# VectorE's order in a transformer block of MoE, attention and MoE: low weight parts moved to the gate products, statistics and latents reordered

## What was changed

Low parts of e11, e00, e01 and wa are made among the gate products instead of some among the downs; wb stays among the downs. ScalarE's high part of wa moves along, which the new layout of xh_1 and xl_1 allows: each tile's two parts now stand side by side, so that wa's place is free after half the tiles and wb's after all. In attention's prologue the statistics of the first sequence come ahead of the last low part of the query weights, latents are copied and squared tile by tile, and vlat is written behind cq. The second sequence's statistics move from ahead of the first maxima to behind the first group's reciprocals (and GpSimd's power for them likewise).

```diff
@@ -187,10 +187,10 @@
         apart.close()
 
         turned = ExitStack()
-        xh_1 = sb("xh_1", [P, NT, KH, P], F32R, c=turned)
-        xl_1 = sb("xl_1", [P, NT, KH, P], F32R, c=turned)
+        xt_1 = sb("xt_1", [P, NT, 2, KH, P], F32R, c=turned)
         turned.close()
-        xh_all, xl_all = (xh_1, xh_2), (xl_1, xl_2)
+        xh_all = (xt_1[:, :, 0, :, :], xh_2[:, :, :, :])
+        xl_all = (xt_1[:, :, 1, :, :], xl_2[:, :, :, :])
         wea_h = sb("wea_h", [P, NE, HID], F32R)
         wea_l = sb("wea_l", [P, NE, HID], F32R)
         web_1 = sb("web_1", [P, NE, HID], F32R)
@@ -1004,9 +1004,9 @@
                     ready = {"gate": (sp_gs, 16), "up": (sp_gu, 16), "sd": (sp_sd, 48), "qa": (sp_qa, 16),
                              "wa": (sp_wa, 16), "wb": (sp_wb, 16)}
                     act.wait_ge(*(ready[name] if name in ready else (sp_we[name], 16)))
-                    if name == "wa":
-
-                        act.wait_ge(t_u, NT)
+                    if name in ("wa", "wb"):
+
+                        act.wait_ge(t_u, NT // 2 if name == "wa" else NT)
                     if name == "sd":
                         w = SHARED_CHUNKS[2][1]
                         copy(wsd_h[:, 0:2, :], wsd_raw[:, 0:2, :])
@@ -1071,13 +1071,13 @@
                 nc.scalar.preload_act_table(ACT.Silu)
                 for t in range(NT):
                     gated(t)
-                    if f == 0 and t % 2 and t // 2 < 6:
+                    if f == 0 and t % 2 and t // 2 < 7:
                         high_weights(HIGH[2 + t // 2])
                 n = DOWNS_FIRST[f]
                 for t in range(n):
                     high_hidden(t)
-                    if f == 0 and t in (2, 5):
-                        high_weights("wa" if t == 2 else "wb")
+                    if f == 0 and t == 2:
+                        high_weights("wb")
 
                 def high_rx(s):
                     act.wait_ge(t_rx, S0 + s + 1)
@@ -1133,18 +1133,19 @@
                         act.wait_ge(t_ax, 2 * b + j + 1)
                         copy(xh[j][:, :, :], B[6 + j][:, 0:HID].rearrange("p (k n) -> p k n", k=KH)).then_inc(a_ax, 1)
 
-                def copy_latents(b):
-                    for j in range(2):
+                def copy_latents(b, js=range(2)):
+                    for j in js:
                         act.wait_ge(t_qa, 2 * b + j + 1)
                         copy(qa[:, j, :], B[6 + j][:, 0:QA]).then_inc(a_qa, 1)
 
-                def mean_squares(b):
-                    act.wait_ge(a_qa, 2 * b + 2)
-                    for j in range(2):
+                def mean_squares(b, js=range(2)):
+                    act.wait_ge(a_qa, 2 * b + js[-1] + 1)
+                    for j in js:
                         for i, (a, w) in enumerate(((0, QLR), (QLR, KVL))):
                             last = fn(cq[:, j, :, :].rearrange("p k n -> p (k n)")[:, a:a + w], qa[:, j, a:a + w], ACT.Square, scale=float(w) ** -0.5,
                                       accum_out=ms[:, j, i:i + 1])
-                    last.then_inc(a_ms, 1)
+                    if 1 in js:
+                        last.then_inc(a_ms, 1)
 
                 def high_latents(b, par):
                     for j in range(2):
@@ -1216,8 +1217,9 @@
                 high_output_weights(0)
                 high_output_weights(1)
                 high_x(0)
-                copy_latents(0)
-                mean_squares(0)
+                for j in range(2):
+                    copy_latents(0, (j,))
+                    mean_squares(0, (j,))
                 high_output_weights(2)
                 high_output_weights(3)
                 high_latents(0, 0)
@@ -1500,8 +1502,8 @@
                         for i in (4, 7):
                             last = V.memset(B[i][96:P, 2 * P:3 * P], 0.0)
                         last.then_inc(v_zero, 1)
-                    if f == 0 and t in (8, 9, 10, 12):
-                        low_weights({8: "sd", 9: "e10", 10: "qa", 12: "e11"}[t])
+                    if f == 0 and t in (8, 9, 10, 11, 12, 13, 15):
+                        low_weights({8: "sd", 9: "e10", 10: "qa", 11: "e11", 12: "e00", 13: "e01", 15: "wa"}[t])
 
                 n = DOWNS_FIRST[f]
                 low_hidden(0)
@@ -1509,8 +1511,8 @@
                     if t + 1 < n:
                         low_hidden(t + 1)
                     add_down(t)
-                    if f == 0 and t in (1, 3, 5, 8):
-                        low_weights({1: "e00", 3: "e01", 5: "wa", 8: "wb"}[t])
+                    if f == 0 and t == 5:
+                        low_weights("wb")
 
                 def low_rx(s):
                     dve.wait_ge(a_rx, S0 + s + 1)
@@ -1630,9 +1632,10 @@
                         V.tensor_scalar(flat[:, 0:QLR], qa[:, j, 0:QLR], r0, None, ALU.mult)
                         V.tensor_scalar(flat[:, QLR:2 * P], qa[:, j, P:QLR], r0, None, ALU.mult)
                         V.tensor_scalar(flat[:, 2 * P:2 * P + KVL], qa[:, j, QLR:QLR + KVL], r1, None, ALU.mult)
-                        V.tensor_scalar(vlat[par][j][:, :], qa[:, j, QLR:QLR + KVL], r1, None, ALU.mult)
                     if 1 in js:
                         V.tensor_tensor(cq[:, :, 2, KVL:P], kr[:, :, 0, :], kr[:, :, 1, :], ALU.add).then_inc(v_cq, 1)
+                    for j in js:
+                        V.tensor_scalar(vlat[par][j][:, :], qa[:, j, QLR:QLR + KVL], rr[:, j, 1:2], None, ALU.mult)
 
                 def low_latents(b, par):
                     for j in range(2):
@@ -1704,15 +1707,15 @@
                 link.at(linked[0])
                 low_query_weights(0, 0)
                 low_query_weights(0, 1)
+                low_query_weights(1, 0)
                 combine(0, 0)
-                low_query_weights(1, 0)
-                low_query_weights(1, 1)
                 combine(0, 1)
                 dve.wait_ge(sp_keep, NKEEP * 16)
                 dve.wait_ge(v_c, TPS)
                 variances(0)
+                low_query_weights(1, 1)
+                normalise(0)
                 low_output_weights(0)
-                normalise(0)
                 low_output_weights(1)
                 low_x(0)
                 combine(0, 2)
@@ -1733,11 +1736,8 @@
                     for gi in range(NHG):
                         c = NHG * b + gi
                         end = last and gi == NHG - 1
-                        if not last:
-                            if gi == 0:
-                                if first:
-                                    dve.wait_ge(v_c, 2 * TPS)
-                                variances(b + 1)
+                        if gi == 0 and not last and not first:
+                            variances(b + 1)
                         for u in range(NUNIT):
                             maxima(c, u)
                             if u == 0 and gi == 1 and not last:
@@ -1753,6 +1753,9 @@
                         if not end:
                             rotate_queries(c + 1)
                         reciprocals(c, 2)
+                        if gi == 0 and first:
+                            dve.wait_ge(v_c, 2 * TPS)
+                            variances(b + 1)
                         if gi == 2 and not last:
                             rotate_key(b + 1)
                             latents(b + 1, 1 - par, (0,))
@@ -1881,9 +1884,8 @@
                 def sequence(b, par, first, last):
                     for gi in range(NHG):
                         c = NHG * b + gi
-                        if gi == 0:
-                            if not last:
-                                rstd_of(b + 1)
+                        if gi == 0 and not last and not first:
+                            rstd_of(b + 1)
                         probabilities(c, 0)
                         if gi == 2 and not last:
                             rms_of(b + 1)
```

## The computation

```python
x = x + 0.5 * ffn(layernorm(x), gate_w, shared_wg, shared_wu, shared_wd, exp_wg, exp_wu, exp_wd)
x = x + attn(layernorm(x), w_qa, q_a_ln_w, w_qb, w_kva, kv_a_ln_w, w_kvb, w_o)
x = x + 0.5 * ffn(layernorm(x), the same weights)

def ffn(x):                                   # 2048 tokens, 8 experts of 176, 2 of them for each token
    scores = sigmoid(x @ gate_w.T)
    w, idx = top_k(scores, 2);  w = w / (w.sum(-1) + 1e-20) * 2.5
    shared = silu(x @ shared_wg.T) * (x @ shared_wu.T) @ shared_wd.T        # hidden 352
    h = silu(einsum('td,efd->etf', x, exp_wg)) * einsum('td,efd->etf', x, exp_wu)
    routed = (w[..., None] * einsum('etf,edf->etd', h, exp_wd)[idx, tokens]).sum(1)
    return shared + routed

def attn(x):                                  # 16 heads, query latent 192, key latent 64, rope part 64
    q = rms_norm(x @ w_qa.T, q_a_ln_w) @ w_qb.T           # per head 128 + 64 (rope on the 64)
    ckv = x @ w_kva.T                                     # 64 latent + 64 rope key
    kv = rms_norm(ckv[..., :64], kv_a_ln_w) @ w_kvb.T     # per head 128 key + 128 value
    return softmax(causal(q_full @ k_full.T * 192 ** -0.5)) @ v  @ w_o.T
```

## Baseline

| | |
|---|---|
| time, median of 3 runs | 783.16 us (782.89 to 786.64) |
| profiled execution: its own time, its span | 784.36 us, 782.4 us |
| TensorE (PE) busy | 699.4 us, 89% |
| VectorE (DVE) busy | 558.0 us, 71% |
| ScalarE (ACT) busy | 448.6 us, 57% |
| GpSimd (POOL) busy | 359.2 us, 46% |
| granted TensorE clock, mean of the span | 0.968 of full speed |
| granted clock, 70 to 103 us (downs) | 1.00 in each stretch of 3 to 7 us |
| granted clock, 205 to 210 us and 230 to 235 us | 0.50 and 0.59 |

### Profiler output for the unedited kernel

How to read it: one execution, slowest core, us unless ns; L and a number is a source line. 1 busy time by engine, 2 the same in 40 slices (tenths; PEclk the granted TensorE clock), 3 DMA queues, 4 the chain that set the end, 5 groups by cost and what they waited for, 6 DMA issues and landing times.

```text
span 782.4 us, 17218 instructions
## 1 busy us (share of the span) xinstructions
PE 699.4 (89%) x4706; PEld 605.8 (77%) x4706; DVE 558.0 (71%) x1717; ACT 448.6 (57%) x1439; POOL 359.2 (46%) x476
## 2 busy tenths in 40 slices
PE   4999899999769879999999999999997897999991
PEld 2798789888658768778787878878885797999981
DVE  5876777775656867778797787878665854677755
ACT  5534346565337657677776777767675322566640
POOL 2466225455036745434434543543442564355545
PEclk9799999999889999999999999999999999899996
DMA  9533149972402100000000000000003342344437
GB/s 316 226 121 103 58 134 268 283 236 82 149 0 81 42 1 2 1 3 0 0 0 0 0 0 0 0 0 0 1 2 134 146 151 87 99 130 137 120 124 246
DMA packets 40837, 68.14 MB, mean 87 GB/s; under 512 B 10000, under 2 KB 27888, under 8 KB 39472
## 3 DMA queue, kind: packets, MB, share of 16 engines
q1 hardware_dynamic: 33952, 48.15, 20.2%
q0 software_dynamic: 6816, 19.15, 6.5%
HBM read 41.85 MB, written 28.63 MB: 90 GB/s over the span
## 4 chain that ended last, share of the span: by engine, by line
PE 42%; issue 24%; POOL 18%; DVE 10%; DMA 3%; ACT 2%; POOLq 0%; SPq 0%; DVEq 0%; ACTq 0%
PE B L463 10%; PE B L465 8%; PE B L464 8%; POOL prob L1866 8%; POOL xs_d L1804 4%; POOL qsb L1860 3%; PE B L890 2%; PE B L737 2%; PE B L859 2%; DVE nmax L1668 2%; DVE B L1667 1%; PE B L875 1%; DMA yg<-yt_d 1%; PE B L780 1%; PE B L779 1%
## 5 line engine op out<-in xcount | busy, mean ns | idle before, releaser
L1866 POOL TENSOR_TENSOR prob<-prob,rcp 128x512 f32<-128x512 f32 x96 | 98.8, 1040 | 150.7 <-DVE rcp L1673 150.7
L1174 ACT ACTIVATE prob<-B,nmax 128x128 f32<-128x128 f32 (+1 forms) x256 | 106.1, 431 | 34.2 <-DVE nmax L1668 34.2
L1823 POOL DMA_INDIRECT yt_d<-yb,dest x78 | 77.2, 990 | 89.1 <-ACT yb L1106 77.1
L1804 POOL DMA_INDIRECT xs_d<-xn,slot x64 | 66.0, 1031 | 50.7 <-issue 32.3
L1668 DVE TENSOR_REDUCE nmax<-B 128x2 f32<-128x512 f32 (+1 forms) x96 | 66.4, 692 | 3.3
L1273 DVE TENSOR_TENSOR qtl<-B,qth 128x512 fp32r<-128x512 f32 x32 | 22.1, 690 | 62.9 <-ACT qth L1164 62.9
L463 PE MATMUL B<-we_h,rxh 128*128 x156 | 59.1, 379 | 4.9 <-DVE rxl L1273 2.2
L890 PE MATMUL B<-ident,prob 128*128 128x128 f32 x384 | 57.7, 280 | 0.3 <-ACT pt L1182 0.3
L859 PE MATMUL B<-ident,qsb 128*128 128x128 f32 x256 | 40.3, 281 | 16.6 <-POOL qsb L1860 16.5
L1174 ACT ACTIVATION_READ_ACCUMULATOR prob<-B,nmax 128x1 f32 x256 | 55.0, 215 | 0.0
L1093 ACT ACTIVATE rsilu<-B 128x176 f32<-128x176 f32 x78 | 24.8, 317 | 52.0 <-PE B L465 52.0
(11 more groups left out here) (243 smaller groups left out, 2417.2 us busy)
## 6 DMA issues: line engine op xcount, KB each, us to landing
xs<-xs_d SPq DMA_DIRECT2D x78, 136.0 KB
yg<-yt_d SPq DMA_DIRECT2D x16, 256.0 KB, 4.6
we_raw<-in_we SPq DMA_DIRECT2D x4, 704.0 KB, 9.6
xs_d<-in_padrows SPq DMA_DIRECT2D x16, 136.0 KB, 2.9
keep_d<-web SPq DMA_DIRECT2D x8, 256.0 KB
yg_kv<-yt_d SPq DMA_DIRECT2D x8, 256.0 KB, 2.7
web<-keep_d SPq DMA_DIRECT2D x2, 1024.0 KB, 9.8
out<-x SPq DMA_DIRECT2D x16, 128.0 KB, 3.9
```

The lines of the kernel that those rows point to most:

```text
L1174: last = fn(prob[:, u, i * w:(i + 1) * w], B[u][:, i * w:(i + 1) * w], ACT.Exp, bias=nmax[:, u, i:i + 1], accum_out=rsum[:, u, i:i + 1])
L1804: G.indirect_dma_start(out=xs_d[:, :], out_offset=bass.IndirectOffsetOnAxis(slot[:, t, j:j + 1], 0), in_=xn[:, t, :], in_offset=None).then ...
L1823: G.indirect_dma_start(out=yt_d[:, :], out_offset=bass.IndirectOffsetOnAxis(dest[:, s % 4:s % 4 + 1], 0), in_=yb[:, s % NY, :], in_offset= ...
L1866: G.tensor_tensor(place, place, rcp[:, u, 0:nh].unsqueeze(2).broadcast_to([P, nh, 512 // nh]), ALU.mult).then_inc(g_n, 1)
```

## Measured

Change in run time: -0.68%.

The kernel after takes 777.05 us (median), the kernel before 782.45 us in the same comparison: a ratio of 0.9932 with a 95% interval of 0.9913 to 0.9951, so 5.3 us less (3.8 to 6.8). One of the 20 runs of the kernel after took 1336.8 us and is left out of the ratio. The forecast was 778.0 us.

What follows compares the result with a forecast made beforehand. TensorE was taken as the limit, busy for 89% of the span. Terms of 1.5 + 1.3 + 1.0 - 0.4 + 1.4 = 4.8 us, plus 0.4 us for the clock, led to 778.0 us, range 774.8 to 780.8.

Steps and rivals of the forecast that it cites:

- the three terms for waits: Downs 1.5 us, attention's start 1.3 + 1.0 - 0.4 us, second sequence's statistics 1.4 us; 4.8 us together.
- the term for the clock: Whole kernel: shorter TensorE idle may give back a little more granted clock, 0.4 us added.
- Downs: First block's shared down products: two expert parts moved behind gate products free about 1.5 us; moving wea about zero.
- Prologue, waits: Attention's start: low query parts off the path 1.3 us, squares and vlat about 1.0, low latents delayed 0.4.
- Second statistics: First sequence: statistics moved behind the first maximum take 1.37 us off the chain ending in the 3.87 us idle.
- Later sequences: Attention after the first sequence: vlat only changes places on VectorE, zero gain.
- The strongest way to the other side: First down: wea idles TensorE over 2.5 us, clock halves some 5 us, later gains lost; 784 us, slower given 0.03.

## Afterwards

### Why the prediction was right

**Main cause.** The kernel became 5.3 us faster (3.8 to 6.8) because TensorE, the limiting engine, stands idle less for VectorE and GpSimd in three places (some 4.0 us of the 5.5 us that the traces show), and because at two of them it then spends less time at the lower of its two clock levels (some 1.4 us). In traces, the stretch of the downs became 1.15 us shorter. Attention's prologue (first query weight product to first scores) fell from 31.50 us, the mean of three kernels with the old order there (30.51 to 32.67), to 29.02 us, the mean of four with the new (28.41 to 29.43): 2.5 us. The first sequence (first scores to the third sequence's transposes) fell from 66.09 us (three) to 64.26 us (four): 1.8 us. Together 5.5 us. With the two parts at attention's start and no change among the downs the kernel became 3.8 us faster (1.8 to 5.7).

The forecast was 5.2 us, but that it came so close is partly luck: the three terms for waits came out 0.8 us smaller together, and the term for the clock 1.0 us larger.

**Downs: forecast 1.5 us, found 1.15.** The step said that two expert parts moved behind gate products free some 1.5 us, and that moving the wea part (the low part of wa) is worth about zero, since its 2.28 us then stand before the first down, where TensorE has nothing else. From the last gate product to the first down it now takes 3.29 us instead of 1.49 (1.80 lost), and from there to the first expert step's low part 25.72 instead of 28.67 (2.95 gained). The waits behind the two expert parts were 0.75 and 0.78 us. The second is gone, and of the first 0.51 us stays, because ScalarE's cast of web (1.90 us from 74.91 us) now delays a high hidden part there; the step gave that earlier cast no cost. The wea part took a wait of 1.45 us away and made the idle before the first down 1.79 us longer (0.88 to 2.67), a loss of 0.3 us where the step had zero. That is 0.7 us by the waits; the other 0.5 us lies in no wait of the list. With this part alone the trace has the same 1.15 us, but the time did not show it (ratio 1.0008, 0.9984 to 1.0032). In that trace a wait for a store stopped TensorE for 2.23 us in the expert steps and the clock fell behind it. That the steps regularly give an earlier start back was tried by holding them back by 6 us in the kernel after: they took 90.61 us against 90.48, so they do not. The 1.15 us is shown in place and not resolved in the time.

**Prologue, waits: forecast 1.9 us, found 1.6.** The forecast had three terms: 1.3 us from the query parts that leave the chain to the normalised x, 1.0 from squares and vlat off the chain to the latents, and 0.4 lost on the low latents. A kernel with the old order and extra transposes on TensorE has the clock at its higher level all through here, and the kernel after has it up to the first query product, so the two separate order from clock. From the end of the first output weights' matmuls to the first down projection it took 4.31 us (kernel before 4.68) and the kernel after 3.20: 1.1 us by order, as part of what the normalised x gains (1.5 us: its transposes begin 1.43 instead of 2.95 us behind those matmuls) is lost waiting for the low x (0.70 to 1.11 us). From there to the transposes of the latents it took 7.11 us, the kernel after 6.36: 0.75 us. From there to the first query product 1.88 and 2.11: 0.23 us lost. The sum is 1.6 us. What the prologue gained beyond that, 2.5 - 1.6 = 0.9 us, is put down to the clock.

**Second statistics: forecast 1.4 us, found 1.26 by itself.** With TensorE kept busy by extra transposes in the old order, the stretch from the first scores to the second sequence's transposes was 13.53 us; with the statistics moved it was 12.27 us in all four kernels that have them so, both at the granted clock of 1.00 up to there. The three instructions, 1.37 us on VectorE, left the chain nearly whole.

**Clock: forecast 0.4 us, found 1.4.** This term was mis-sized: 0.9 us in the prologue and 0.5 in the first sequence (its 1.8 us less the 1.3 of the statistics). Adding useless transposes to TensorE's two long idle stretches, with VectorE's order untouched, made the kernel 3.0 us faster (ratio 0.9962, 0.9938 to 0.9987). In the prologue that was worth 2.1 us (29.36 against 31.50). The new order does not get all of that, because the clock fell in the prologue of each of its four kernels too. In two it fell in the down projections, in two, the kernel after among them, only at the first query product:

| kernel | 12 down projections, first to last start | first query product to first scores |
|---|---|---|
| old order, three kernels | 3.09, 2.75, 3.10 us | 6.70, 5.31, 5.31 us |
| old order with extra transposes | 1.71 us | 5.30 us |
| new order, four kernels | 1.72, 1.72, 2.42, 2.71 us | 6.89, 6.89, 5.32, 5.31 us |

At the higher level the two take about 1.7 and 5.3 us. If the four kernels of the new order had had it throughout, their prologue would have taken some 27.8 us (an estimate: 29.36 less the 1.6 us of order), and they took 29.02. So the new order still pays some 1.3 us for the clock there, and the old one 2.1. With so few traces the difference of 0.9 us is a rough figure.

Behind the second idle all four kernels with the statistics moved kept the clock (idle 2.6 us, four transposes in 0.63 us), and all three with the old statistics and no extra transposes lost it (idle 3.9 us). So the second sequence's transposes came 2.4 us sooner after the first scores (12.27 against 14.71, the mean of the three). But some 50 us later, behind an idle of 3.2 us, the kernels that had kept the clock lost it, and the three others did not: 0.5 to 0.7 us given back (51.9 to 52.1 us instead of 51.3 to 51.4 between the second and the third sequence's transposes). The kernel with extra transposes lost it there for longer (52.75 us) and so all that it had won in the first sequence. The Trainium skill, in "TensorE: Matmul & The Clock Gate" under "What's actually happening", states that an idle TensorE is throttled to 1.2 GHz and a busy one runs at 2.4. The traces agree with the two levels: the starts of down projections lie 0.27 us apart at a granted clock of 0.50, and 0.15 at 1.00.

**Later sequences: forecast zero, found zero.** Moving vlat behind cq only changed the order on VectorE there; each later sequence took 45.86 us before and after, within 0.03.

**The strongest way to the other side** said that the wea part makes TensorE idle over 2.5 us before the first down and that its clock then halves. The idle came, 2.67 us, but the granted clock stayed at 1.00 from 70 to 100 us, so it cost its own length and nothing more.

### What to carry to other kernels

Ask of each wait of the limiting engine what stands ahead of its releaser in that engine's program and could be done while it waits anyway: work on VectorE costs nothing where the next input has not arrived (here before the first combine's data, or during GpSimd's turn). Where TensorE idles for some microseconds, read the granted clock and the durations of the matmuls behind the idle, for the cost can be twice the wait (here the second idle became 1.2 us shorter and the stretch around it 2.4 us). A shorter idle does not always keep the clock: look further on for the place where it falls instead. Measure such a gain to an event well behind the place, as a clock kept at one idle stretch can be lost at the next.

### What the runs showed of the hardware

Work without a use can pay: 48 transposes of the identity, 2.35 and 3.22 us of TensorE, placed in two idle stretches, took 3.0 us off the kernel (1.0 to 4.8).

The length of an idle stretch did not decide by itself what the clock did. Behind 2.6 us the clock stayed at its higher level in four kernels of four; behind 3.2 us it stayed in the three kernels in which it had fallen 50 us earlier, and fell in the five in which it had not; behind 3.9 us it fell in three of three. Before the x transposes it fell behind 3.0 to 3.1 us in three of three; behind 1.4 to 1.6 us it fell within the down projections in two kernels, and in two others only some 10 us after that idle, behind further stops of 1.1, 0.9 and 1.2 us. So one trace is no measure of this term.

GpSimd's indirect stores are slower while VectorE makes low weight parts. Timeline of GpSimd in the kernel after:

```profile
61.17 0.96 POOL L1807 DMA_INDIRECT xs_d<-xn,slot  x1 [0.30 <-issue]
62.43 2.30 POOL L1807 DMA_INDIRECT xs_d<-xn,slot  x1 [0.30 <-issue]
65.03 1.66 POOL L1807 DMA_INDIRECT xs_d<-xn,slot  x1 [0.30 <-issue]
...
70.23 2.90 POOL L1807 DMA_INDIRECT xs_d<-xn,slot  x1 [0.30 <-issue]
73.43 0.96 POOL L1807 DMA_INDIRECT xs_d<-xn,slot  x1 [0.31 <-issue]
74.69 0.96 POOL L1807 DMA_INDIRECT xs_d<-xn,slot  x1 [0.30 <-issue]
```

The one of 2.90 us spans the wea part (70.00 to 72.29), whose two operands both lie in SBUF; while VectorE made htl from a PSUM bank (75.05 to 75.61), the last one took 0.96. The Trainium skill, "GPSIMD Engine Reference", section "Specifications", says that GpSimd's SBUF interface is shared with VectorE and contended when VectorE has two SBUF inputs; the trace agrees. TensorE did not wait for these stores here: the steps' first tiles were loaded from 85.28 us, and TensorE came to them at 97.69 us.
